# Another order of work in pairs 0 to 2 of a two-stage kernel: mixing matmuls, weight differences and row copies

**Profiler page.** One profiled execution on the slowest core, in us unless ns is written; L12 is line 12 of the kernel. 1 busy time (PEld: TensorE's weight loads), 2 busy tenths in 40 slices (PEclk: granted clock), 3 DMA queues, 4 the chain that ended last, 5 costly groups with the idle time before them and its releaser, 6 DMA issues.

```text
span 483.5 us, 10489 instructions
## 1 busy us (share of the span) xinstructions
PE 458.4 (95%) x3500; PEld 452.7 (94%) x3500; DVE 325.9 (67%) x831; ACT 186.0 (38%) x420; POOL 100.7 (21%) x107
## 2 busy tenths in 40 slices
PE   5996866999979999999999999999999999999997
PEld 4995856999979999999999999999999999999997
DVE  5775434896876758576767768585767676685844
ACT  5651153451633434253343434352433334343511
POOL 4022100230402213040504031130405050311300
PEclk9999796999989999999999999999999999999999
DMA  7963047025052432507070614324060706152102
GB/s 253 327 236 55 1 132 222 3 69 199 1 181 88 158 112 84 186 12 254 0 264 2 214 52 169 97 91 175 28 238 0 266 0 222 44 177 91 62 28 88
DMA packets 23483, 58.98 MB, mean 122 GB/s; under 512 B 6613, under 2 KB 8561, under 8 KB 23434
## 3 DMA queue, kind: packets, MB, share of 16 engines
q1 hardware_dynamic: 23314, 58.58, 36.5%
q10 hardware_dynamic: 144, 0.07, 0.1%
HBM read 40.48 MB, written 18.14 MB: 121 GB/s over the span
## 4 chain that ended last, share of the span: by engine, by line
PE 88%; DVE 5%; issue 3%; ACT 2%; SPq 1%; DMA 1%; DVEq 0%; ACTq 0%
PE p_p L1035 69%; PE p_o L1053 3%; PE p_o L1072 3%; PE p_o L1055 3%; PE p_o L1054 3%; PE p_o L1073 3%; DVE wl L734 1%; PE p_p L1090 1%; DMA w_raw<-in_w 1%; SPq L435 1%; PE p_o L1090 1%; PE p_p L1061 1%; DMA g_aggw<-aggw_all 1%; ACT wh L540 1%; DVE w_raw L725 1%
## 5 line engine op out<-in xcount | busy, mean ns | idle before, releaser
L1035 PE MATMUL p_p<-wh,xh 128*128 128x274 f32 (+1 forms) x880 | 259.7, 295 | 3.5 <-DVE csx L740 1.1
L1035 PE MATMUL p_p<-wh,xl 128*128 128x274 f32 (+1 forms) x880 | 256.6, 292 | 0.0
L1035 PE MATMUL p_p<-wl,xh 128*128 128x272 f32 (+1 forms) x864 | 252.4, 292 | 0.6 <-DVE wl L719 0.6
L1035 PEld LDWEIGHTS p_p<-wh,xh 128*128 128x128 f32 x880 | 169.2, 192 | 4.5 <-DVE csx L740 1.4
L1035 PEld LDWEIGHTS p_p<-wh,xl 128*128 128x128 f32 x880 | 169.3, 192 | 0.0
L1035 PEld LDWEIGHTS p_p<-wl,xh 128*128 128x128 f32 x864 | 165.2, 191 | 0.9 <-DVE wl L719 0.9
L484 POOL TENSOR_TENSOR ubias<-bias,gbias 128x136 f32<-128x136 f32 x16 | 8.0, 499 | 278.0 <-DVE usplit L824 277.9
L593 ACT ACTIVATE zh<-sv 128x274 fp32r<-128x274 f32 (+1 forms) x56 | 24.2, 433 | 87.1 <-DVE sv L795 86.9
L802 DVE TENSOR_TENSOR xin<-p_o,xin 128x274 f32<-128x274 f32 (+2 forms) x128 | 52.0, 416 | 6.6 <-PE p_o L1073 5.5
L783 DVE TENSOR_TENSOR zl<-sv,zh 128x274 fp32r<-128x274 f32 (+1 forms) x56 | 34.7, 620 | 19.6 <-ACT zh L593 19.0
L1053 PE MATMUL p_o<-zh,bd 128*128 128x272 f32 (+1 forms) x128 | 37.9, 296 | 9.7 <-DVE zl L783 9.2
(11 more groups left out here) (136 smaller groups left out, 566.8 us busy)
## 6 DMA issues: line engine op xcount, KB each, us to landing
xin<-in_x SPq DMA_DIRECT2D x32, 512.0 KB, 4.1
raw<-in_xt SPq DMA_DIRECT2D x31, 512.0 KB, 4.7
out<-xin SPq DMA_DIRECT2D x30, 512.0 KB, 5.1
w_raw<-in_w SPq DMA_DIRECT2D x8, 274.0 KB, 6.9
w_raw<-in_w SPq DMA_DIRECT2D x8, 272.0 KB, 5.7
g_aggw<-aggw_all SPq DMA_DIRECT2D x8, 128.0 KB, 2.9
aggw<-g_aggw SPq DMA_DIRECT2D x14, 64.0 KB, 3.9
out<-xin SPq DMA_DIRECT2D x4, 137.0 KB, 3.0
```

The costliest lines, as they stand in the source:

```text
L1035: last = nc.tensor.matmul(o[:, 0:W[r]], a, m, start=start and p == 0, stop=stop and p == 2, skip_group_check=True)
```

**Starting point.**

| | before |
|---|---|
| time, median of 3 runs (lowest to highest) | 483.82 us (483.20 to 484.71) |
| the profiled execution: its time, its span | 485.3 us, 483.5 us |
| PE busy | 458.4 us (95%), 3500 matmuls |
| DVE busy | 325.9 us (67%) |
| ACT busy | 186.0 us (38%) |
| POOL busy | 100.7 us (21%) |
| mean granted clock of TensorE | 0.977 of full speed |
| PE's share of the chain that ended last | 88% |

**Task.**

```python
h = gelu(gelu(cond @ W0 + b0) @ W1 + b1)
att = softmax(h @ W2 + b2)                      # 64 x 8
agg_w = einsum('bk,koi->boi', att, weight)      # a 64 x 64 mixing matrix for each b
y = einsum('boi,bih->boh', agg_w, x) + (att @ bias_k)[:, :, None]
out = x + y @ W.T + b + lora(y)                 # lora: rank 8, 16, 32 or 64, the argmax of y @ gate_w.T + gate_b
```

**Change tried.** On PE, the eight mixing matmuls move from round 0 of pair 1 to pair 0's second round (the last of them stays in pair 1), and write product banks `pa` and `pb` instead of two banks of `p_o`. The semaphore of the row copies is split by round, and that of the mixing stores by part. ACT evicts the chunks in pair 0. DVE and ACT take the weight differences at other places between the pieces in pairs 0 to 2, and DVE takes the kernel's halves and pair 1's mixing matrices earlier. SP copies and stores in the same new order. The diff's core:

```diff
-        ps_aggw = (p_o[0:NB, 0, :], p_o[0:NB, 2, :])
+        ps_aggw = [(pb, pa, pb, pa, pb, pa, pb, pb)[n][0:NB, :] for n in range(KCH)]
...
-        s_rows = sem("s_rows")
+        s_rows = [sem(f"s_rows{r}") for r in range(2)]
...
 # SP
-            sum_rows(0)
-            sum_rows(1)
             sp.wait_ge(s_kern_hl, 2)
             for n, rows in enumerate((kern_h, kern_l)):
...
+            sum_rows(0)
+            sum_rows(1)
+            sp.wait_ge(s_clear, 7)
             sp.wait_ge(s_k_stored, 16 * 2)
...
+            for n in range(KN[0]):
+                store_mixing_chunk(n)
...
 # POOL, s_sums
                     if is_pair(i, j, 1):
-                        pool.wait_ge(s_z, product(0, 0, 1, Z12))
                         pool.wait_ge(s_bt_lo, 1)
...
 # ACT, end of pair 0
             a_hi(0, 1, A11)
+            mixing_evict(0)
+            mixing_evict(1)
+            a_hi(0, 1, A12)
+            for n in range(2, 6):
+                mixing_evict(n)
             z_hi(0, 0, 1, Z12)
-            a_hi(0, 1, A12)
+            mixing_evict(6)
...
 # ACT, a pair's step (one: pair 1, two: pair 2)
+                if one:
+                    mixing_evict(7)
                 bd_hi(i, j, 0)
                 if one:
-                    for n in range(KCH):
...
+                    act.wait_ge(s_aggw_stored[0], 16 * KN[0])
+                    t_hi(1, R22)
...
                 z_hi(i, j, 0, Z11)
                 if one:
+                    t_hi(1, R11)
                     s_hi(i, j, S2)
-                    act.wait_ge(s_aggw_stored, 16 * KCH)
-                    t_hi(1, R22)
...
 # DVE, pair 0
+            dve.wait_ge(s_kern_s_in, 16)
+            nc.vector.tensor_copy(kern_h[:, :], kern_s[:, :]).then_inc(s_kern_hl, 1)
             cs_lo(1)
             z_lo(0, 0, 0, Z22)
+            dve.wait_ge(s_kern_hl, 1)
+            nc.vector.tensor_tensor(kern_l[:, :], kern_s[:, :], kern_h[:, :].bitcast(F32), ALU.subtract).then_inc(s_kern_hl, 1)
             w_lo(8)
             w_lo(9)
             z_lo(0, 0, 0, Z12)
             w_lo(10)
+            mixing_weights(1, 0)
             z_lo(0, 0, 0, Z21)
-            w_lo(11)
+            for m in range(11, 14):
+                w_lo(m)
+            mixing_weights(1, 1)
+            w_lo(14)
+            w_lo(15)
...
             route(0, 0)
...
+            dve.wait_ge(s_wl, 16)
+            t_sum(1, R11, R12, R11)
             cs_lo(3)
             z_lo(0, 0, 1, Z22)
-            mixing_weights(1, 0)
-            mixing_weights(1, 1)
+            t_sum(1, R12, R22, R12)
+            dve.wait_ge(s_tsum[1], 4)
+            t_sum(1, R22, R22, R11)
+            a_lo(0, 1, A11)
...
 # DVE, a pair's step: pair 2's low differences
                 add(i, j, 1, SU2)
                 if two:
-                    dve.wait_ge(s_tsum[0], 6)
-                    t_sum(0, R21, R21, R22)
+                    t_lo(0, R22)
...
                 add(i, j, 1, SV)
+                if two:
+                    t_lo(0, R11)
...
                 z_lo(i, j, 1, Z12)
+                if two:
+                    t_lo(0, R12)
                 residual(i, j, 1, Z11)
                 if not last:
                     s_lo(i, j + 1, S2)
-                if is_pair(i, j, TERMWISE):
-                    for n in T_LOWS:
-                        t_lo(0, n)
+                if two:
+                    t_lo(0, R21)
...
 # PE, pair 0
             transpose_u(0, 0)
-            pe.wait_ge(s_cs_lo, 4)
+            pe.wait_ge(s_cs_lo, 3)
             other_units(1, 2)
+            pe.wait_ge(s_att_rows, 1)
+            pe.wait_ge(s_k_rows, 16 * 6)
+            pe.wait_ge(s_zl, piece(0, 0, 1, Z22))
+            mixing_chunk(0)
+            pe.wait_ge(s_utc, 1)
+            mixing_chunk(1)
             pe.wait_ge(s_bt_lo, 1)
-            pe.wait_ge(s_rows, 16 * 14)
+            pe.wait_ge(s_rows[0], 16 * 8)
             for n in (Z11, Z22, Z12, Z21):
                 lora(0, 0, 0, n)
-            other_units(1, 3)
+            pe.wait_ge(s_cs_lo, 4)
+            other_units(1, 3, (2, 3))
+            mixing_chunk(4)
+            mixing_chunk(5)
+            pe.wait_ge(s_rows[1], 16 * 6)
             for n in (Z11, Z22):
                 mix(0, 0, 1, n)
                 lora(0, 0, 1, n)
+            mixing_chunk(6)
```

More of the change, by code:

```diff
@@ L234, in adaln_ffn @@
         s_aggw_ev = sem("s_aggw_ev")
-        s_aggw_stored = sem("s_aggw_stored")
+        s_aggw_stored = [sem(f"s_aggw_stored{m}") for m in range(2)]
         s_aggw_in = sem("s_aggw_in")
@@ L389, in sum_rows @@
                 for row in (ROW_GH, ROW_GL):
-                    sp.dma_start(bt_l[row:row + 1, cols].bitcast(F32), csx[0:1, cols]).then_inc(s_rows, 16)
+                    sp.dma_start(bt_l[row:row + 1, cols].bitcast(F32), csx[0:1, cols]).then_inc(s_rows[n // 2], 16)
                 sp.wait_ge(s_cs_lo, n + 1)
-                sp.dma_start(bt_l[ROW_GH + 1:ROW_GH + 2, cols].bitcast(F32), csx[64:65, cols]).then_inc(s_rows, 16)
+                sp.dma_start(bt_l[ROW_GH + 1:ROW_GH + 2, cols].bitcast(F32), csx[64:65, cols]).then_inc(s_rows[n // 2], 16)
             def mixing_weights(i, j):
@@ L412, in _, with store_mixing_chunk @@
                     sp.dma_start(part[row:row + K, :].bitcast(F32), g_kern[n][:, cols]).then_inc(s_k_rows, 16)
+            sp.wait_ge(s_b_hi, 1)
+            sp.dma_start(bt_l[ROW_BH:ROW_BH + 1, :].bitcast(F32), b_h.bitcast(F32)).then_inc(s_rows[0], 16)
+            sp.wait_ge(s_b_lo, 1)
+            sp.dma_start(bt_l[ROW_BL:ROW_BL + 1, :].bitcast(F32), b_l).then_inc(s_rows[0], 16)
             sum_rows(2)
             sum_rows(3)
+            def store_mixing_chunk(n):
+                m, at = (0, n) if n < KN[0] else (1, n - KN[0])
+                sp.wait_ge(s_aggw_ev, n + 1)
+                sp.dma_start(g_aggw.rearrange("b i o -> b (i o)")[:, n * BANK:(n + 1) * BANK],
+                             aggw_all[m][:, at * BANK:(at + 1) * BANK]).then_inc(s_aggw_stored[m], 16)
+            for n in range(KN[0]):
+                store_mixing_chunk(n)
             def store(i, j, t):
@@ L422, in step @@
                 last = is_pair(i, j, PAIRS - 1)
+                if is_pair(i, j, 1):
+                    for n in range(KN[0], KCH):
+                        store_mixing_chunk(n)
                 if not last:
@@ L431, in step @@
                 if is_pair(i, j, 1):
-                    for n in range(KCH):
[L433 to L437, removed]
+                    for m in range(2):
+                        sp.wait_ge(s_aggw_stored[m], 16 * KN[m])
                 if not last:
@@ L607, in u_transposed, with mixing_evict @@
                 nc.scalar.activation(ut_h1[0:R, :], src[0:R, :], ACT.Copy).then_inc(s_utc, 1)
+            def mixing_evict(n):
+                m, at = (0, n) if n < KN[0] else (1, n - KN[0])
+                act.wait_ge(s_aggw_mm, n + 1)
+                nc.scalar.activation(aggw_all[m][:, at * BANK:(at + 1) * BANK], ps_aggw[n], ACT.Copy).then_inc(s_aggw_ev, 1)
             act.wait_ge(s_cond0_in, 16)
@@ L658, in step @@
                 one = is_pair(i, j, 1)
+                two = is_pair(i, j, TERMWISE)
                 if early(i, j, 0):
@@ L664, in step @@
                     snapshot(i, j, 0)
+                if one:
+                    mixing_evict(7)
                 bd_hi(i, j, 0)
                 if one:
[L667 to L672, removed]
+                    act.wait_ge(s_aggw_stored[0], 16 * KN[0])
+                    t_hi(1, R22)
+                else:
                     s_hi(i, j, S1)
@@ L685, in step @@
                     s_hi(i, j, S1)
-                    t_hi(1, R11)
-                    s_hi(i, j, S3)
                     t_hi(1, R12)
@@ L690, in step @@
                 if one:
+                    s_hi(i, j, S3)
+                    t_hi(1, R21)
                     s_hi(i, j, S4)
-                    t_hi(1, R21)
                 z_hi(i, j, 0, Z21)
+                if two:
+                    act.wait_ge(s_aggw_stored[1], 16 * KN[1])
+                    t_hi(0, R22)
                 snapshot(i, j, 1)
@@ L697, in step @@
                     a_hi(i, j + 1, A11)
+                if two:
+                    t_hi(0, R11)
                 z_hi(i, j, 1, Z11)
@@ L701, in step @@
                 u_transposed(i, j)
+                if two:
+                    t_hi(0, R12)
                 z_hi(i, j, 1, Z22)
@@ L705, in step @@
                 z_hi(i, j, 1, Z12)
-                if is_pair(i, j, TERMWISE):
-                    for n in T_LOWS:
-                        t_hi(0, n)
+                if two:
+                    t_hi(0, R21)
             run(act, step)
@@ L900, in _ @@
             w_lo(10)
+            mixing_weights(1, 0)
             z_lo(0, 0, 0, Z21)
-            w_lo(11)
+            for m in range(11, 14):
[3 more added lines that the diff above has]
+            w_lo(15)
+            dve.wait_ge(s_b_hi, 1)
```

(68 more changed lines are left out.)

**Effect.** New time over old: 0.9519, so faster.

| | before | after |
|---|---|---|
| time, median of 4 runs each, taken together | 483.77 us | 460.90 us (459.73 to 461.88) |
| ratio after to before, 95% interval | | 0.9519 (0.9499 to 0.9538) |
| the profiled execution: its time, its span | 485.3 us, 483.5 us | 460.56 us, 458.8 us |
| PE busy in that span | 458.4 us | 448.3 us |
| PE idle in that span (span less busy) | 25.1 us | 10.5 us |

The changed kernel is 22.9 us faster. The two profiled spans differ by 24.7 us, since the profiled execution of before was itself 1.5 us above its median. Of the 24.7 us, 14.6 are idle time of PE that is gone, and 10.1 are busy time that is gone, though PE still executes 3500 matmuls.

A forecast was written before the change was run, and what follows sets the result against it. TensorE never waits in steady state, so only its waits in pairs 0 to 3 could go: 12.9 us idle plus 7.7 us slow running, 20.6 us off 483.8, gives 463.2 us; predicted 463.0 us, range 458.5 to 469.0 us.

The forecast's parts named there:

- The sum: Pairs 0 to 3: TensorE's waits of 12.9 us plus slow running of 7.7 us, 20.6 us off 483.8, gives 463.2 us.
- smaller waits that go and short ones that come: Smaller waits that also go and short new ones that come, taken as equal, about 2 us each.
- the slow stretch behind the 3.7 us wait: First of five disturbed stretches, after the wait ahead of the low-rank products: 2.3 us lost to slow matmuls.
- Slow running: Pairs 0 to 3: after pauses TensorE runs at a lower clock; five stretches lose 7.7 us together.
- The rows for the first products are awaited alone: Ahead of the low-rank products: splitting one wait for all 14 row copies removes the 3.7 us wait.
- its term: Pair 2: low differences placed between pieces instead of after them; the last disturbed stretch's slow running counted at 1.4 us.
- The rival: 30 to 40 us: VectorE falls behind, TensorE waits 12.9 us, clock falls; about 486 us; chance of slower 0.04.

**Why the prediction was right.**

**The main cause.** Most of the gain is the mixing weights' own chain in pair 1: eight matmuls, ScalarE's evictions, the stores, and then the weight differences, which must wait for the stores. In the trace of the kernel before, TensorE waited 0.9 us at these matmuls and 3.9 and 2.2 us for low halves behind them, and lost 4.0 us more by slow running from 70 to 88 us, 11.0 us together. The first line gives a wait's total, times and longest, the others the wait in brackets:

```profile
PE p_o L1176 <- ACT aggw_all L670: 0.9, 2, 0.4
73.97 0.56 PE L1053 MATMUL p_o<-zh,bd 128*128 128x272 f32 x1 [3.86 <-DVE zl L783]
82.16 0.39 PE L1053 MATMUL p_o<-zh,bd 128*128 128x272 f32 x1 [2.19 <-DVE zl L783]
```

With this chain put back into pair 1 as it was, the rest of the change kept, the kernel took 476.8 us beside 485.3 us for the kernel before, a ratio of 0.9837 instead of 0.9519: 15.4 of the 23 us were lost again. Of these, 2.0 us are a wait for an output bank that the kernel before does not have, so by estimate some 13 us can be put down to the chain.

Two things made the chain costly. SyncE issued the eight stores behind an output store that was itself late; moving the stores ahead of it was worth 6.0 us in the kernel with the chain put back, and as the only change to the kernel before it gave 480.3 beside 484.2 us, a ratio of 0.9907 or 4.5 us, with ScalarE waiting 1.1 us for the stores instead of 7.8. The rest, some 9 us in the kernel with the chain put back and with the 2.0 us wait among them, is what the earlier place of the matmuls and the order of the halves on ScalarE and VectorE are worth; there TensorE still waited 2.6 us behind the evictions. These two were not taken apart.

**The sum held.** The step that added up waits (12.9 us) and slow running (7.7 us) gave 463.2 us; measured were 460.9 us. Idle time fell by 14.6 us and busy time by 10.1 us in the profiled executions, both somewhat more than counted. One reason is that the profiled execution of before was 1.5 us above its median. Another is that smaller waits that go and short ones that come were taken as equal: 3.5 us of the smaller ones went (1.1 and 1.0 us ahead of products, 0.9 us at the mixing matmuls, 0.5 us for an output bank), and 1.6 us of short ones are there after the change. A third is the slow stretch behind the 3.7 us wait, counted at 2.3 us, which took about 3.0 us.

**Slow running was rightly put down to the pauses.** With 28 useless matmuls of 3.5 us in all put into the 3.7 us pause of the kernel before, the next stretch, from 50 to 56 us, ran at a granted clock of 1.00 instead of 0.55, and the kernel was 2.7 us faster (ratio 0.9944) with more work. The Trainium skill, "TensorE: Matmul & The Clock Gate", section "What's actually happening", says that the throttled state is the default and that activity releases it; this run agrees, with 39 matmuls in those 6 us instead of 30 once the pause was filled with activity.

**One step named a cause that did not decide it.** "The rows for the first products are awaited alone" was given as what removes the 3.7 us wait. With all rows awaited together again in the changed kernel, the time was 460.7 us, no slower, and TensorE waited 0.53 us there. The pause stays away without the split, because kernel halves, their loads and the row copies all come earlier; which of these counts was not taken apart, and the split alone was not tried in the kernel before. So the wait went as forecast, while the reason given is not what keeps it away in the changed kernel. All of pair 0's new order, by subtraction of what the undone parts lost, is worth about 1.2% or 5.6 us, or some 7.6 us if the 2.0 us wait for an output bank is taken out of what the chain lost; it was not run alone.

**Pair 2 was worth less than its term.** The prediction had the four low differences in one block cost 2.6 us of waiting and 1.4 us of slow running at pair 2's end. Put back into one block in the changed kernel, they cost 2.3 us by the ratios, with overlapping intervals, and a pause of 2.6 us in the trace. The slow stretch did not follow in the profiled execution, the fastest of four; the mean clock of two others (0.995 and 0.991) shows some slow running, at a place that was not traced.

**The rival did not come.** The strongest way to a slower kernel was that VectorE, given more work early, falls behind from 30 to 40 us. It was busy 9.74 of 10.00 us there, and TensorE did all its 81 matmuls without a wait. The prediction had judged so from the order of VectorE's program, in which the weights' low halves still come before TensorE wants them.

**What to carry to other kernels.**

When the bottleneck engine waits, follow the chain through the queue that issues the transfers: stores that stand behind a late, unrelated store in one engine's program are late too, and moving them is a change of a few lines. Count a pause together with the slow matmuls behind it, by matmuls per microsecond from the first slow one on; a filler in the pause shows whether the slow stretch belongs to it. And undo the parts of a change one at a time: the split wait, which looked like the plain reason for one term, could be undone at no cost that was measured.

**What the runs showed of the hardware.**

**A pause of one length does not always slow TensorE.** At pair 2's end the kernel before paused for 2.62 us and then ran slowly; the kernel before with 28 useless matmuls in its earlier 3.7 us pause, which has the same work here, also paused for 2.62 us and did not. Stretches (busy us by engine with instructions, granted clock, DMA share, GB/s), the pause and what came behind it, first of the kernel before, then of the one with the useless matmuls:

```profile
133.60:136.22 2.62, 0.00 (x1) 0.00 (x1) 2.47 (x6) 0.95 (x4) 0.00 (x0) 1.00 0.00 0
136.22:139.60 3.38, 3.38 (x18) 3.38 (x19) 3.29 (x10) 2.34 (x6) 0.00 (x0) 0.66 0.54 158
```
```profile
129.74:132.36 2.62, 0.01 (x2) 0.00 (x1) 2.47 (x6) 0.95 (x4) 0.00 (x0) 1.00 0.00 0
132.36:135.70 3.34, 3.34 (x24) 3.16 (x25) 3.25 (x10) 2.74 (x7) 0.00 (x0) 1.00 0.54 178
```

So the slow stretch behind a pause of this length, 1.4 us in the prediction's sum, differs from one execution to another and is not a fixed price. The same holds for the 3.7 us pause ahead of the low-rank products. The 32 matmuls behind it took 7.07 us in the trace of the kernel before, and 5.59 us, behind a pause of 3.66 us, in that of the kernel before with its mixing stores moved ahead, which has the same work up to there:

```profile
49.52:55.11 5.59, 5.59 (x32) 5.59 (x33) 2.03 (x5) 0.00 (x0) 2.02 (x3) 0.69 0.00 0
```

**VectorE's differences are slowed by GpSimd's sums.** A subtraction of weights (128x548) took 0.72 us each time in the kernel before, and up to 1.8 us after the change, when GpSimd worked at the same time. After the change VectorE's four pieces of `t_sum` from 43.3 us run beside GpSimd's sums (the timelines of VectorE and of GpSimd: start, us, engine, line, operation):

```profile
43.28 5.21 DVE L749 TENSOR_TENSOR w_raw<-w_raw 128x548 f32<-128x548 f32 x4
```
```profile
41.91 1.66 POOL L513 TENSOR_TENSOR s_raw<-s_raw,raw 128x512 f32<-128x512 f32 x1
43.54 1.77 POOL L515 TENSOR_TENSOR s_raw<-raw 128x512 f32<-128x512 f32 x1
45.28 1.77 POOL L518 TENSOR_TENSOR s_raw<-raw,s_raw 128x512 f32<-128x512 f32 x1
```

In the kernel before, four such pieces of the same size from 58.5 us, with GpSimd idle, took 2.64 us. The Trainium skill, "SBUF — State Buffer", section "Who interferes with whom", says that a VectorE instruction with two SBUF inputs contends with a GpSimd instruction that reads SBUF; the trace agrees, 5.21 against 2.64 us, and GpSimd's own operations took up to 1.77 us where about 1.28 us was the rule. It cost little here: TensorE's wait right behind it, for outputs that VectorE took after the differences, was 0.4 us.
